# A two-layer graph network: small operations reordered on GpSimd and VectorE in the dense stage, messages and transposed copies interleaved on ScalarE in the attention stage

### What is the reference?

```python
h = relu(layernorm(x))
# GAT: softmax over the edges that enter a node, per head
e = leaky_relu(al_src[src] + al_dst[dst], 0.2)
alpha = softmax of e over equal dst
y = segment_sum((h @ W)[src] * alpha, dst) + bias + h @ W_res + b_res
x = x + (gamma * (y - mean(y)) * rsqrt(var(y) + 1e-5) + beta)

h = relu(layernorm(x))
# GCN twice: deg counts the entering edges, self-loop included
conv(z, W, b) = segment_sum((z @ W)[src] * (deg[src] * deg[dst]) ** -0.5, dst) + b
z = conv(conv(h, W1, b1), W2, b2)
x = x + where(z >= 0, z, prelu_a * z)
```

### What was edited?

In the dense stage VectorE computes the small `nb1` (minus mean times inverse deviation) ahead of the product of `y` with gamma, and GpSimd's order becomes the tag gathers or scatters, `zs`, `nd` (x plus beta), pow calls, where it was `nd`, `zs`, tags, pow calls. In the attention stage GpSimd takes the pow for y's norm two gathers earlier, VectorE computes `nby` behind the first `normalise` in place of ahead of the sums, and ScalarE takes the messages of columns 0 and 1, the turned copies of columns 0 and 1, the messages of columns 2 and 3, and the copies of columns 2 and 3, where it was four and four. No operation is added or left out.

```diff
             @block.vector
             def _(dve):
                 def step(i, b):
+                    if runs(i, 4, G):
+                        g, c = i - 4, (b - 4) % U
+                        dve.wait_ge(r1_ready, g + 1)
+                        after(dve, n1_ready, g - 1)
+                        nc.vector.scalar_tensor_tensor(nb1[c % 2][:], mv1[c % 2][:, :, 0], -1.0, r1[c % 2][:],
+                                                       ALU.mult, ALU.mult).then_inc(nb1_ready, 1)
                     if runs(i, 3, G):
                         g, c = i - 3, (b - 3) % U
                         for h in range(2):
...
                             nc.vector.tensor_tensor(y, y, gamma_d[:].unsqueeze(1).broadcast_to([P, HT, D]), ALU.mult
                                                     ).then_inc(yg_ready, 1)
-                    if runs(i, 4, G):
-                        g, c = i - 4, (b - 4) % U
-                        dve.wait_ge(r1_ready, g + 1)
-                        after(dve, n1_ready, g - 1)
-                        nc.vector.scalar_tensor_tensor(nb1[c % 2][:], mv1[c % 2][:, :, 0], -1.0, r1[c % 2][:],
-                                                       ALU.mult, ALU.mult).then_inc(nb1_ready, 1)
...
                 def step(i, b):
+                    tag_step(i)
+                    if runs(i, 5, G):
+                        g, c = i - 5, (b - 5) % U
+                        for m in range(K):
+                            pool.wait_ge(zp_ready, K * g + m + 1)
+                            after(pool, zt_ready, K * (g - 1) + m + 1)
+                            passed(pool)
+                            nc.gpsimd.tensor_scalar(zs[:, m, :, :], zp[c % 2][:, m, :, :], am_col[:, m:m + 1],
+                                                    abz_col[:, m:m + 1], ALU.mult, ALU.add).then_inc(zs_ready, 1)
                     if runs(i, 0, G):
                         pool.wait_ge(x_loaded[b], (b_count(i, b, 0) + 1) * 16)
...
                         last.then_inc(xb_ready, 1)
-                    if runs(i, 5, G):
...
-                    tag_step(i)
...
                         if runs(i, 0, S):
                             gather_node(i, b, 1)
-                            gather_source(i, q, 1)
-                            gather_node(i, b, 2)
                         if runs(i, 3, S + 1):
                             g, r = i - 3, (b - 3) % 2
                             pool.wait_ge(vy_ready, g + 1)
                             after(pool, yn_ready, g - 1)
                             nc.gpsimd.tensor_tensor(ry[r][:], vy[r][:], neg_half[:, 0:Q], ALU.pow).then_inc(ry_ready, 1)
                         if runs(i, 0, S):
+                            gather_source(i, q, 1)
+                            gather_node(i, b, 2)
                             gather_source(i, q, 2)
...
-                        if runs(i, 3, S + 1):
-                            g, q = i - 3, (b - 3) % 2
-                            dve.wait_ge(ry_ready, g + 1)
-                            after(dve, yn_ready, g - 1)
-                            nc.vector.scalar_tensor_tensor(nby[q][:], mvy[q][:, :, 0], -1.0, ry[q][:], ALU.mult, ALU.mult
-                                                           ).then_inc(nby_ready, 1)
...
                                 sums(i - 2, (b - 2) % 2, c)
                                 if c % 2 == 1:
                                     normalise(i - 2, (b - 2) % 2, c // 2)
+                            if c == 1 and runs(i, 3, S + 1):
+                                g, q = i - 3, (b - 3) % 2
+                                dve.wait_ge(ry_ready, g + 1)
+                                after(dve, yn_ready, g - 1)
+                                nc.vector.scalar_tensor_tensor(nby[q][:], mvy[q][:, :, 0], -1.0, ry[q][:], ALU.mult, ALU.mult
+                                                               ).then_inc(nby_ready, 1)
...
                             act.wait_ge(wt_ready, g + 1)
-                            for c in range(Q):
-                                messages(g, q, c)
-                        if runs(i, 1, S):
-                            for c in range(Q):
-                                turn_copy(i - 1, c)
+                        for n in range(2):
+                            if runs(i, 2, S):
+                                for c in (2 * n, 2 * n + 1):
+                                    messages(i - 2, (b - 2) % 2, c)
+                            if runs(i, 1, S):
+                                for c in (2 * n, 2 * n + 1):
+                                    turn_copy(i - 1, c)
```

### What did one profiled run look like?

One profiled execution on the slowest core, in us unless ns is written; L12 is line 12 of the kernel. 1 busy time (PEld: TensorE's weight loads), 2 busy tenths in 40 slices (PEclk: granted clock), 3 DMA queues, 4 the chain that ended last, 5 costly groups with the idle time before them and its releaser, 6 DMA issues. The chain is left out here.

```text
span 3986.8 us, 65819 instructions
## 1 busy us (share of the span) xinstructions
PE 3126.0 (78%) x14210; PEld 2277.9 (57%) x14210; DVE 3309.3 (83%) x9459; ACT 2422.5 (61%) x6300; POOL 3043.0 (76%) x3463
## 2 busy tenths in 40 slices
PE   3999999999999999999995888888888300177777
PEld 2666666666666666666663766676666300144444
DVE  5999999999999999999996677777777655577776
ACT  2888888888888888888884445544445433211111
POOL 4999998999999999899994555555555377677777
PEclk9999999999999999999997867777777655587887
DMA  3767766677766767666673555445554388777775
GB/s 116 251 244 253 248 248 246 243 254 247 251 250 248 253 245 254 239 249 251 245 254 130 158 164 165 160 160 169 167 167 162 134 281 292 242 254 243 249 242 191
DMA packets 243906, 878.81 MB, mean 220 GB/s; under 512 B 51561, under 2 KB 55499, under 8 KB 218712
## 3 DMA queue, kind: packets, MB, share of 16 engines
q1 hardware_dynamic: 177592, 726.01, 51.2%
q0 software_dynamic: 66208, 151.80, 12.4%
HBM read 312.76 MB, written 568.62 MB: 221 GB/s over the span
## 5 line engine op out<-in xcount | busy, mean ns | idle before, releaser
L805 PE MATMUL ps_y<-w_ya,h0t 128*128 128x256 f32 x3136 | 715.8, 382 | 3.1 <-DVE ps_y L567 3.1
L781 PE MATMUL ps_z<-h1t,w 128*128 128x512 f32 x1568 | 705.4, 592 | 0.0
L805 PEld LDWEIGHTS ps_y<-w_ya,h0t 128*128 128x128 f32 x3136 | 584.6, 191 | 76.5 <-DVE ps_y L567 3.3
L710 ACT ACTIVATE n<-x,nb,r 128x256 f32<-128x256 f32 x784 | 406.6, 589 | 280.2 <-DVE nb L549 280.2
L658 POOL TENSOR_TENSOR nd<-xg,beta_b 128x512 f32<-128x512 f32 x392 | 490.6, 1273 | 46.5 <-DMA xg<-in_x 46.5
L1064 POOL DMA_INDIRECT ndg<-nodes,index x197 | 196.0, 995 | 372.2 <-DVE x1e L1285 279.8
L781 PEld LDWEIGHTS ps_z<-h1t,w 128*128 128x128 f32 x1568 | 282.6, 190 | 281.2 <-issue 281.2
L731 ACT ACTIVATE nd<-xg,nb,r 128x256 f32<-128x256 f32 x784 | 405.4, 592 | 36.5 <-DVE nb L572 36.5
L632 POOL TENSOR_TENSOR r<-ve,neg_half 128x4 f32<-128x4 f32 x392 | 402.4, 1027 | 30.7
L561 DVE SCALAR_TENSOR_TENSOR x<-ps_y,ry,nd 128x256 f32<-128x256 f32 x784 | 340.4, 476 | 23.1 <-POOL ry L632 23.1
L760 PEld LDWEIGHTS ps_td<-ident,n 128*128 128x128 f32 x1568 | 169.3, 141 | 315.9 <-issue 301.5
(11 more groups left out here) (298 smaller groups left out, 7587.2 us busy)
## 6 DMA issues: line engine op xcount, KB each, us to landing
nodes<-nd SPq DMA_DIRECT2D x196, 1024.0 KB, 4.0
xg<-in_x SPq DMA_DIRECT2D x196, 512.0 KB, 6.3
rows<-n SPq DMA_DIRECT2D x196, 512.0 KB, 4.8
out_x<-og SPq DMA_DIRECT2D x196, 512.0 KB, 6.5
partial<-acc SPq DMA_DIRECT2D x49, 544.0 KB
x_slots<-x1e SPq DMA_DIRECT2D x49, 512.0 KB
rows<-n1e SPq DMA_DIRECT2D x49, 512.0 KB, 5.5
h1own<-rows SPq DMA_DIRECT2D x49, 512.0 KB, 5.7
```

Source lines behind the costliest of these rows:

```text
L710: last = nc.scalar.activation(n1[c][:, t, 0:D], x1[c][:, t, :], ACT.Relu, bias=nb1[c % 2][:, t:t + 1], scale=r1[c % 2][:, t:t + 1])
L781: last = nc.tensor.matmul(ps_z[m][:], w_12[:, k, m * P:(m + 1) * P], h1t[c % 2][:, k, :, :].rearrange("p t n -> p (t n)"), start=k == 0, s ...
L805: last = nc.tensor.matmul(o, h0t[c % 2][:, h * HT + t, k, :], w_sum[:, k, :], start=False, stop=t == HT - 1 and k == K - 1, skip_group_che ...
```

### How fast was the old version?

| | |
|---|---|
| median of 3 runs | 3991.32 us (3990.14 to 4001.37) |
| profiled execution: its own time, its span | 3988.49 us, 3986.8 us |
| busy over the span: TensorE, VectorE, ScalarE, GpSimd | 78%, 83%, 61%, 76% |
| dense, 200 to 1800 us: busy TensorE, VectorE, ScalarE, GpSimd | 1475, 1565, 1377, 1459 us of 1600; granted clock 1.00 |
| attention, 2200 to 2900 us: the same | 598, 516, 353, 394 us of 700; granted clock 0.74 |

### What did the forecast say?

The prediction took GpSimd to set the dense stage's pace, with VectorE as full, and TensorE's attention steps to be broken by waits for copies and ye. Sum: 3991 - 30 - 80 = about 3880 us, range 3800 to 3950.

### Did it help?

Faster: a run takes 3.8% less time than it did.

The changed kernel takes 3844.01 us (median, 3841.22 to 3846.2), against 3996.35 us (3990.14 to 4001.64) for the kernel before in the same runs: a ratio of 0.9619, 95% interval 0.96 to 0.9638, or some 152 us less. The profiled execution spans 3844.5 us, 142.3 us less than the profiled one of before.

A forecast was written before the change was run, and what follows sets the result against it.

The forecast's parts named there:

- The dense stage: Dense stage: L572 drops to about 0.15 us behind GpSimd's new order; only GpSimd's wait for VectorE goes, 30 us saved.
- The slower case: Dense stage: L572 or another operation still waits, nb holds the gamma product; 98 us, half attention gain, about 4050 us; chance 0.07.
- The attention: Attention stage: TensorE's waits for ScalarE's copies and for ye make 135 us over 49 steps; 60% saved, 80 us.
- The clock: Attention stage: a higher clock with shorter TensorE gaps could add to the gain; no size given.

### Why was the prediction right in its sum, and wrong in what carried the attention's share?

The main cause is the place of one small VectorE operation in the attention stage. `nby` (minus mean times inverse deviation, for the norm of y) needs a pow that GpSimd computes behind five gathers. VectorE stood at `nby` with ready work behind it: the sums along equal destinations, the normalisation, and `ye`, the addition that reads a product out of PSUM before TensorE may write the next one there. With `nby` moved behind the first normalisation, and nothing else changed, the kernel takes 3901.74 us, 94 us less, of the 152 us that the whole change gives. GpSimd's order in the dense stage alone gives 39 us (3953.21 us). ScalarE's interleaving of messages and copies alone gives 17 us (3975.04 us).

The stall that the move removes, in the kernel before (timeline, first GpSimd, then VectorE, then TensorE; start us, us, operation, idle before it):

```profile
2406.85 0.96 POOL L1059 DMA_INDIRECT hs<-nodes,index  x1 [0.30 <-issue]
2408.12 0.96 POOL L1064 DMA_INDIRECT ndg<-nodes,index  x1 [0.30 <-issue]
2409.11 1.04 POOL L1089 TENSOR_TENSOR rye<-vy,neg_half 128x4 f32<-128x4 f32 x1
```

```profile
2406.57 0.36 DVE L1234 TENSOR_TENSOR head<-acc,wt 128x256 f32<-128x256 f32 x1
2410.25 0.16 DVE L1243 SCALAR_TENSOR_TENSOR nby<-mvy,rye 128x4 f32<-128x4 f32 x1 [3.31 <-issue]
...
2412.88 0.69 DVE L1214 TENSOR_TENSOR ye<-ps_ye,an 128x512 f32<-128x512 f32 x1
```

```profile
2413.63 0.39 PE L1414 MATMUL ps_ye<-bias_ya,ones 3*128 3x264 bf16 x1 [2.33 <-DVE ye L1214]
...
2413.95 2.13 PE L1416 MATMUL ps_ye<-w_ya,ht 128*128 128x264 f32 x4
```

VectorE ends `head` at 2406.93 us and begins `nby` at 2410.25 us, right behind the end of the pow at 2410.15 us. The view names "issue" and not GpSimd as the cause; the times on the two engines do. Behind it `ye` ends at 2413.57 us, and TensorE, which has waited for it for 2.33 us, begins the next product.

**The dense stage: right, a little small.** The prediction said that a small VectorE operation, `nb` at L572, was stretched to 1.27 us by GpSimd's addition `nd`, that the new order of GpSimd would free it, and that only GpSimd's wait for VectorE would be saved since GpSimd's own work sets the pace: 30 us. Measured are 39 us from the traces of the whole change and 39 us with GpSimd's order alone; L572 fell from 1098 to 153 ns in the mean (179 ns with the order alone). In 200 to 1800 us GpSimd now waits 0.3 us for VectorE's moments, where it waited 28.4 us (some 36 us over the stage; the prediction took 30 of them), and VectorE waits 111.5 us for GpSimd: the freed microsecond of each group became VectorE's idle time, as said. The Trainium skill, "SBUF — State Buffer", section "Who interferes with whom", says that a VectorE operation with two inputs in SBUF contends with a GpSimd operation that reads SBUF, and that the later one waits. The trace agrees: L572 reads two tiles in SBUF and was stretched, and L561, which reads PSUM, one tile in SBUF and a column of scalars, took 476 ns in the mean before and 475 ns after.

**The slower case: not there.** The prediction's slower case had L572 still stretched and VectorE's gamma product held up by `nb1` in front of it, 0.5 us a group. With `nb1` ahead of the gamma product alone the kernel took 3996.63 us, a ratio of 1.0007 (0.9995 to 1.0019), although L572 was still stretched there (772 ns in the mean). VectorE waited 60.6 us for `r` in 1600 us, and L572 took 50.4 us less in all: the wait stood about where the stretching had been.

**The attention: 80 us forecast, 106 us measured, by another division.** The step that failed is the pricing of the stalls. The prediction added up two waits of TensorE in 2200 to 2900 us, 72.4 us for ScalarE's copies and 29.5 us for `ye`, made them 135 us over the stage and took 60% of that; the stall at `nby` counted only through the smaller of the two. The runs show the reverse. With ScalarE's order alone TensorE's wait for the copies fell by 23 us, but its wait for `ye` rose by 48 us, and 17 us were left; with `nby` moved alone 94 us were gained. Two waits in one engine's list are not two prices: what is taken from the first can lengthen the second, as long as the same engine elsewhere (here VectorE at `nby`) sets when the second ends.

The size came near in part by luck. The sums over the whole stage, 48 steps, show it (busy us of each engine in the stretch of the first number; the means behind them are per part of the view and play no part here). In order: the kernel before, the changed one, ScalarE's order alone, `nby` moved alone (its slowest execution).

```profile
sum 917.48, PE 783.50 PEld 630.46 DVE 677.96 ACT 466.64 POOL 506.34; mean PE 16.67 PEld 13.41 DVE 14.42 ACT 9.93 POOL 10.77
```

```profile
sum 811.66, PE 727.83 PEld 590.43 DVE 674.73 ACT 455.66 POOL 508.69; mean PE 17.33 PEld 14.06 DVE 16.06 ACT 10.85 POOL 12.11
```

```profile
sum 900.89, PE 738.08 PEld 598.70 DVE 677.93 ACT 460.20 POOL 499.66; mean PE 16.05 PEld 13.02 DVE 14.74 ACT 10.00 POOL 10.86
```

```profile
sum 842.47, PE 742.40 PEld 602.13 DVE 675.66 ACT 463.40 POOL 506.58; mean PE 17.27 PEld 14.00 DVE 15.71 ACT 10.78 POOL 11.78
```

TensorE was idle for 134 us before and is idle for 84 us after: 50 us of waiting went, where 80 were forecast. The other 56 of the 106 us are the same matmuls in less time, to which the prediction gave no number. With ScalarE's order alone TensorE's idle time even rose, from 134 to 163 us, and the gain came from its busy time, 45 us less. With `nby` moved, idle time fell by 34 us, near the 39 us that 29.5 us in 37 steps make over 49, and busy time by 41 us.

**The clock: named as an addition, and a large part.** The prediction said that a higher clock "could add to it". By step, the same 106 us are 1.2 us of busy and 1.0 us of idle time, at a granted clock of 0.80 in 2200 to 2900 us for 0.74. Two places in the changed kernel show what stands before a fall (timeline of TensorE, x4 matmuls of one shape):

```profile
2398.50 0.44 PE L1399 MATMUL ps_te<-ident,diff 128*128 128x128 f32 x2 [0.25 <-ACT ht L1319]
...
2399.79 1.16 PE L1418 MATMUL ps_ye<-w_ya,ht 128*128 128x264 f32 x4
...
2413.20 0.44 PE L1399 MATMUL ps_te<-ident,diff 128*128 128x128 f32 x2 [2.55 <-ACT ht L1319]
...
2415.09 0.40 PE L1416 MATMUL ps_ye<-bias_ya,ones 3*128 3x264 bf16 x1 [0.75 <-DVE ye L1214]
2415.41 2.13 PE L1418 MATMUL ps_ye<-w_ya,ht 128*128 128x264 f32 x4
```

Behind a wait of 0.25 us four matmuls take 1.16 us (granted clock 1.00, 2.4 GHz); behind waits of 2.55 and 0.75 us the same four take 2.13 us (0.50, 1.2 GHz). That TensorE's idle gaps are a cause of the low clock, and not only its companion, is borne out by the run in which TensorE did four transposes of each step three times in its wait for the copies: more work, a clock of 0.78 for 0.74, and 3974.62 us, 21 us less. It also delays the copies a little, and a delay without work was not run. The Trainium skill, "TensorE: Matmul & The Clock Gate", section "HAM oscillation — how this bites in real kernels", describes a kernel whose groups of matmuls each start at the low clock since a wait stands before them. The trace agrees in that waits stand before the fall; it differs in that only every second step falls (0.96 and 0.66 in turn), and in that the waits here are for ScalarE and VectorE and not for a DMA.

**What stays open.** How the 106 us divide between idle time that was removed and the clock that this raised can be read from the traces (50 and 56 us) but was not measured apart. The interleaving is worth 17 us alone; what it adds beside the later `nby` (152 - 39 - 94, some 19 us) is a difference of runs and carries their spread. The earlier pow showed no gain of its own: with it and the later `nby` the kernel took 3921.61 us, with the later `nby` alone 3901.74 us; why the pair took longer, and what the earlier pow does in the whole change, is not shown.

### What carries over to other kernels?

Look for the small operation that waits for a result from a slow engine's crowded list, and price it by what stands behind it in its own engine's list, not only by the wait that another engine shows: moving one 0.15 us operation behind work that was ready gave 94 us. When an engine's two waits alternate, removing one may only feed the other, so test each part of a reordering alone. Where matmuls fall to the low clock, a shorter wait can pay twice, once as time and once as clock (here 50 and 56 us); the sum of the waits alone does not tell, since ScalarE's order alone raised TensorE's idle time by 29 us and still ended 17 us earlier.

### What did the runs show of the hardware?

The kernel ended earlier with more for TensorE to do: eight more transposes in each of 49 steps, done in a wait, took 21 us off the kernel (3995.93 to 3974.62 us), with the granted clock of 2200 to 2900 us at 0.78 where it was 0.74. And a VectorE operation of 128x4 elements that takes 0.15 us took up to 1.28 us beside GpSimd's addition; the same trace counts it as 166.9 us of VectorE's busy time in 1600 us, so a busy share of 98% held 9 points of standing still.
